# Attention 0 of a two-layer transformer kernel: scores in two 64-row tiles, one ring of three pairs of banks, row sums in the middle of a pair, output projection last

## The chip, the cores and the metric

One Trainium2 chip, all eight cores. Each core works on its own share of the tokens and none waits for another in the part described here. The metric is the device time of the slowest core in microseconds (us), the median of several runs.

## What is computed

Layer 0 is a transformer block on x of 4 x 1024 tokens x 128 channels: layer norm with modulation, attention with 16 heads of 64 channels, a residual, then an expert layer. Layer 1 is a second block with its own attention and experts. The change touches only the attention of layer 0:

```python
qkv = jnp.einsum('bsd,dthe->bsthe', x, w_qkv) + b_qkv
scores = jnp.einsum('bqhe,bkhe->bhqk', q, k) / jnp.sqrt(64)
scores = scores - 1e9 * (1.0 - causal)
weights = jax.nn.softmax(scores, axis=-1)
answers = jnp.einsum('bhqk,bkhe->bqhe', weights, v)
out = jnp.einsum('bqhe,hed->bqd', answers, w_out) + b_out
```

## The kernel before, in words

attention0 works through 4 batches x 8 pairs of heads = 32 slots. The two heads of a pair lie on partitions 0 to 63 and 64 to 127. A slot i attends pair i (scores, exponents, values), prepares pair i + 1 (projections q, k, v, the row maxima) and closes pair i - 1 (row sums, normalization, output projection). Slot -1 only prepares, slot 32 only closes; slot 0 closes nothing and slot 31 prepares nothing.

Scores are computed transposed, keys on partitions, in 12 units (UNITS): a unit is one tile of 128 keys against up to 512 queries (512 columns six times, 384, 256 and 128 twice each; 4608 in all), and eight units have the causal mask added for 128 columns. Each head needs near float32 precision from float16: q and k are split into a high and a low half (L1072 on ScalarE, L1254 on VectorE). Twelve DMA copies per slot, issued by SyncE (L1143 to L1152), set them up so that a score takes two matmuls of full height: [k_high; k_low] x [q; q] (L1013) and [k_high; shift rows] x [q_low; minus the maximum] (L1015), and one of 128 columns for the mask (L1018). The row maxima subtracted come from 12 "max" jobs, each a pair of 64-row matmuls q x k (L955), reduced on VectorE by a masked custom instruction (L1264) or a plain maximum (L1267). The "shift" job (L964) transposes the negated maxima (L1277).

ScalarE takes the exponent (L1116) into `total` for the first two units and into `probs` for the others; GpSimd adds `probs` into `total` (L1217), ten adds for each head. TensorE multiplies the exponents by v in float32 (L1052, 64 columns of the array for each head, two records for each matmul) into the output banks. After the last unit the "sum" job (L996) adds `total` over its partitions on TensorE; VectorE then transposes (L1282), takes eight reciprocals (L1290), transposes them into `inverse` (L1295) and multiplies the output banks by it (L1300, `normed`). "out" (L1003) projects, and VectorE adds the result to xT (L1350).

PSUM has eight banks: one score bank for each head, four "spare" banks that the jobs use in turn, two output banks. A job waits until the job four before it has been read. A score waits for the exponent of the unit before. The order of the work is written out by hand in STEP_JOBS: at step u TensorE does the jobs of that step, then score u + 1, then values u. The sums come first in a slot, and values 0 wait for `normed`. Each engine has its own program in the same order and executes it strictly in that order. background(i) adds a few jobs in some slots (the hidden state of the next batch, gate logits).

Of the kernel before, what the change touches and what calls it, by code (L numbers as in the profile page):

```python
# [14 lines left out]
P = 128  # L15
BATCH = 4
SEQ = 1024
# [51 lines left out]
for _name, _n in (("ident", P), ("mask_strip", CHUNK), ("mask_kq", P), ("place_ctx", 32), ("place_sum", 32), ("prefer", EXPERTS),  # L69
                  ("key_pad", 1), ("head_rows", 4), ("rot_sign", 1)):  # L70
    CONST[_name] = (_at, _n)
    _at += _n
# [34 lines left out]
def constants():  # L107
# [13 lines left out]
    put("mask_kq", np.where(r[:, None] > r[None, :], far, 0.0))  # L121
# [61 lines left out]
def setup(nc, chip, dram):  # L183

    BT = OWN_TILES
    with ExitStack() as ctx:
# [141 lines left out]
        def _(pool):  # L328
# [6 lines left out]
            for par in range(2):  # L335
                for s in range(2):
                    nc.gpsimd.memset(chip.q_low[par][s][PAD_ROWS[s], :], 0.0)
                    link(nc.gpsimd.memset(chip.k_high[par][s][PAD_ROWS[s], :], 0.0))
            for par in range(2):
                for s in range(2):  # L340
                    link(nc.gpsimd.memset(chip.k_high[par][s][PAD_ROWS[s].start:PAD_ROWS[s].start + 1, :], SH))
# [5 lines left out]
            nc.gpsimd.tensor_copy(chip.mask_kq[:], const(chip, "mask_kq"))  # L347
            for b in POOL_BATCHES:
# [381 lines left out]

def both(k, c):

    return [("max", 0, k, c), ("max", 1, k, c)]


STEP_JOBS = [
    [('sum', 0), ('k', 0), ('q', 0), ('k', 1), ('q', 1)],
    [],
    [('v', 0)],
    both(0, 0) + both(1, 0),  # L740
    both(2, 0) + both(4, 0),
    both(3, 0),
    both(5, 0) + [('out', 0)],
    both(6, 0) + both(4, 1),
    both(7, 0) + both(5, 1),
    both(6, 1),
    both(7, 1),
    [('v', 1), ('out', 1), ('shift', 0), ('shift', 1)],
]
LAST_MAX = (7, 1)  # L750


ACT_STEP = {('k', 0): 0, ('k', 1): 0, ('q', 0): 0, ('q', 1): 0}

CLOSING = ("sum", "out")


STEP_OF = {x: u for u, step in enumerate(STEP_JOBS) for x in step}

H_STEP = 10
H_SLOTS = (2, 3)
W_STEP_ACT, W_STEP_DVE = 5, 10
# [25 lines left out]
def slot_jobs(i, close, prepare):  # L790

    steps = [[x for x in step if (close if x[0] in CLOSING else prepare)] for step in STEP_JOBS]
    steps[H_STEP] += background(i)
    number = {}
    for step in steps:
        for x in step:
            number[x] = len(number)
    return steps, number

HIGHS = 4
HIGH_COPIES, LOW_COPIES = 8, 4

PAD_ROWS = [slice(DH0, 2 * DH0), slice(0, DH0)]
BANKS = 4
# [6 lines left out]
class Job:  # L813


    def __init__(self, first, k):
        n = first + k
        self.bank = n % BANKS
        self.before = n // BANKS
        self.done = n + 1  # L820


def attention0(nc, chip):

    SCALE = 1.0 / (float(np.sqrt(DH0)) * WS * WS)
    with ExitStack() as ctx:
# [6 lines left out]
        def two(name, shape, dt):  # L833
            return [[sb(f"{name}{v}{s}", shape, dt) for s in range(2)] for v in range(2)]

        q_twice = two("q_twice", [P, SEQ], F16)
        q_low, k_high, minus_max = chip.q_low, chip.k_high, chip.minus_max
        q_low_pair, k_low_pair = sb("q_low_pair", [P, SEQ], F16), sb("k_low_pair", [P, SEQ], F16)
        k_both = two("k_both", [P, SEQ], F16)
        v = [sb(f"values0_{parity}", [P, SEQ // P, 2, DH0], F32) for parity in range(2)]  # L840
        total = two("total", [P, SEQ], F32)
        probs = two("probs", [P, CHUNK], F32)
        masked = [sb(f"masked{k}", [P, CHUNK], BF16) for k in range(BANKS)]
        q_pair, k_pair = sb("q_pair", [P, SEQ], F16), sb("k_pair", [P, SEQ], F16)
# [11 lines left out]
        compact = [sb(f"compact{c}", [P, CHUNK // 32], F32) for c in range(2)]  # L856
        inverse = [sb(f"inverse{c}", [P, CHUNK], F32) for c in range(2)]
        normed = [sb(f"normed{c}", [P, CHUNK], F32) for c in range(2)]
        scores = [ctx.enter_context(nc.psum_tensor(f"scores{s}", [P, CHUNK], F32)) for s in range(2)]
        spare = [ctx.enter_context(nc.psum_tensor(f"spare{k}", [P, CHUNK], F32)) for k in range(BANKS)]  # L860
        o_psum = [ctx.enter_context(nc.psum_tensor(f"o{c}", [P, CHUNK], F32)) for c in range(2)]
# [8 lines left out]
        high_ready = sem("high_ready")  # L870
        low_ready = sem("low_ready")
        high_placed, low_placed = sem("high_placed"), sem("low_placed")
# [3 lines left out]
        score_ready = [sem(f"score_ready{s}") for s in range(2)]  # L876
        probs_ready = [sem(f"probs_ready{s}") for s in range(2)]
        pv_done = [sem(f"pv_done{s}") for s in range(2)]
        added = [sem(f"added{s}") for s in range(2)]
# [3 lines left out]
        ADDS = NU - 2  # L883
# [9 lines left out]
        OTHER = ROWS0[::-1]  # L893
        SHIFT_AT = [rows.start for rows in OTHER]

# [12 lines left out]

        def whole(run, slot):
            first, last = 0, BATCH * PAIRS - 1  # L910
            for i in range(-1, last + 2):
                close, prepare, attend = i >= 1, i < last, 0 <= i <= last
                slot(i, i % 2, first, close, prepare, attend)
                first += len(slot_jobs(i, close, prepare)[1])

        @block.tensor
        def _(pe):
# [5 lines left out]
            def run_job(x, job, after, i, parity):  # L923
                out = spare[job.bank]
                nxt, n_par = i + 1, 1 - parity

                pe.wait_ge(bank_free[job.bank], job.before)
                if x[0] in ("q", "k"):
                    batch, pair = where(nxt)
                    _, c = x  # L930
# [4 lines left out]
                    ins = product(out[:], weights(0, t, pair), weights(1, t, pair),  # L935
                                  h_tokens(chip.h_high, batch, c * CHUNK, CHUNK), h_tokens(chip.h_low, batch, c * CHUNK, CHUNK))
                elif x[0] == "v":
                    batch, pair = where(nxt)
                    _, c = x
                    wv = [weights(half, 2, pair) for half in range(2)]  # L940
                    for k in range(CHUNK // P):
                        h_high, h_low = (h_tokens(h, batch, c * CHUNK + k * P, P) for h in (chip.h_high, chip.h_low))
                        o = out[:, k * P:(k + 1) * P]
                        pe.matmul(o, h_high, wv[0], start=True, stop=False)
                        pe.matmul(o, h_high, wv[1], start=False, stop=False)
                        ins = pe.matmul(o, h_low, wv[0], start=False, stop=True)  # L946
                elif x[0] == "max":
                    _, s, k, c = x
                    if s == 0:

                        pe.wait_ge(high_ready, HIGHS * (nxt + 1))

                        pe.wait_ge(bank_free[after.bank], after.before)
                    n = min(P * (k + 1) - CHUNK * c, CHUNK)
                    ins = pe.matmul(out[:, 0:n], q_pair[ROWS0[s], k * P:(k + 1) * P], k_pair[ROWS0[s], c * CHUNK:c * CHUNK + n],  # L955
                                    start=True, stop=True)
                elif x[0] == "shift":
                    _, c = x

                    pe.wait_ge(minus_ready, nxt + 1)  # L960
                    for k in range(4):
                        for s in range(2):
                            at = SHIFT_AT[s]
                            ins = pe.matmul(out[at:at + 32, k * P:(k + 1) * P], minus_max[:, s, 4 * c + k, :], chip.ident16[:],  # L964
                                            start=True, stop=True, tile_position=(0, at))
                elif x[0] == "h":
                    _, batch, c = x

                    pe.wait_ge(normed_tokens, 4 * batch)
                    for k in range(CHUNK // P):  # L970
                        tile = (batch - 1) * OWN_TILES + c * (CHUNK // P) + k
                        ins = pe.transpose(out[:, k * P:(k + 1) * P], chip.tokens[:, tile, :], const(chip, "ident"))
                elif x[0] == "gate":

                    pe.wait_ge(gates_scaled, 1)
                    ins = pe.matmul(out[:, 0:BATCH * EXPERTS], chip.mean_ones[:], chip.gate_scaled[:].rearrange("p b e -> p (b e)"), start=True, stop=True)
                elif x[0] == "tokens":
                    _, batch, c = x
                    for k in range(CHUNK // P):
                        ins = pe.transpose(out[:, k * P:(k + 1) * P], tokens(chip.xT, batch, c * CHUNK + k * P, P), const(chip, "ident"))  # L980
                elif x[0] == "raw":
                    _, batch = x

                    pe.wait_ge(gates_centred, 1)
                    for k in range(OWN_TILES):
                        ins = pe.matmul(out[:, k * EXPERTS:(k + 1) * EXPERTS], tokens(chip.xT, batch, k * P, P), gate_centred[:, batch, :],
                                        start=True, stop=True)
                elif x[0] == "sum":
                    for s in range(2):

                        pe.wait_ge(added[s], ADDS * i)
# [1272 lines left out]
```

## Time and profile before

| | us |
|---|---|
| median of 3 runs (1433.21 to 1528.52) | 1435.49 |
| the profiled execution | 1433.32 |
| its span, slowest core | 1431.4 |
| spans of the eight cores | 1426.1 to 1431.4 |
| mean granted TensorE clock, share of 2.4 GHz | 0.962 to 0.966 |

The span runs from the first to the last instruction of a core; the execution's time adds a little around it. Busy times count the length of instructions; matmuls overlap each other, so their starts tell more than their durations. The granted clock is the share of full speed that the throttle let TensorE have.

### The profile page before, as it was taken

The numbers are of one execution on the slowest core, as the hardware profiler recorded it, in microseconds if no ns is written. First come the engines' busy times: TensorE is split into PE (matmuls) and PEld (weight loads), VectorE is DVE, ScalarE is ACT, GpSimd is POOL, SyncE is SP. The second block draws the span as 40 slices with busy tenths as digits, with TensorE's granted clock in tenths as the row PEclk, the third lists the DMA queues.
The fourth block names the chain that finished last, engine by engine and source line by source line (L and its number), as shares of the span: only waits on it lengthen the run. The fifth ranks groups of instructions, "written<-read, shape, count | busy, mean of one in ns | idle before, by whom it ended". The sixth has DMA issues, their size and how long they took to land. (4 is left out here: it accounts for less than half of the span.)

```text
span 1431.4 us, 24435 instructions; the slowest of 8 cores (1426.1 to 1431.4 us)
## 1 busy us (share of the span) xinstructions
PE 1303.5 (91%) x7914; PEld 519.5 (36%) x7914; DVE 1010.7 (71%) x2530; ACT 774.7 (54%) x1508; POOL 829.2 (58%) x884
## 2 busy tenths in 40 slices
PE   2499999999999999999999999999998994699788
PEld 2233344333344433334443333434343431122133
DVE  4667777777777777777767777777636996777245
ACT  2255555655555465555555554555437862277576
POOL 3456666556667555666655666655556861855256
PEclk9799999999999999999999999999998997699979
DMA  7223222233222222211112321111100002111000
GB/s 213 60 68 77 64 52 52 53 72 84 53 53 52 53 53 69 66 45 45 45 46 47 70 62 45 45 46 45 45 1 1 1 1 86 46 32 36 1 1 8
DMA packets 42097, 71.37 MB, mean 50 GB/s; under 512 B 7260, under 2 KB 11612, under 8 KB 41716
## 3 DMA queue, kind: packets, MB, share of 16 engines
q1 hardware_dynamic: 37812, 67.71, 19.3%
q10 hardware_dynamic: 4160, 2.10, 0.6%
q8 instruction: 65, 1.06, 0.3%
q14 instruction: 60, 0.49, 0.1%
HBM read 19.19 MB, written 0.26 MB: 14 GB/s over the span
## 5 line engine op out<-in xcount | busy, mean ns | idle before, releaser
L1217 POOL TENSOR_TENSOR total<-total,probs 128x512 f32<-128x512 f32 (+3 forms) x640 | 582.3, 945 | 397.3 <-PE o L1052 341.2
L1116 ACT ACTIVATE probs<-scores 128x512 f32<-128x512 f32 (+3 forms) x640 | 266.5, 467 | 361.5 <-PE scores L1018 239.3
L1264 DVE CUSTOM_DVE_ANT_0 masked<-spare,consts_sb 128x128 bf16<-128x128 f32 (+3 forms) x512 | 225.1, 487 | 104.2 <-PE spare L955 102.8
L1052 PE MATMUL o<-probs,values 128*64 128x512 f32 (+3 forms) x1280 | 264.0, 491 | 0.0
L1013 PE MATMUL scores<-q_twice,k_both 128*128 128x512 f16 (+3 forms) x768 | 251.5, 332 | 1.9 <-ACTq L1096 0.9
L1015 PE MATMUL scores<-q_low,k_high 128*128 128x512 f16 (+3 forms) x768 | 248.6, 328 | 0.0
L1267 DVE TENSOR_REDUCE maxima<-spare 128x1 f32<-128x512 f32 x256 | 164.7, 685 | 59.1 <-PE spare L955 54.8
L1610 POOL TENSOR_TENSOR hidden_low<-active,hidden_high 128x512 f16<-128x512 f32 x100 | 116.4, 1169 | 37.4 <-ACT hidden_high L1588 30.3
L1013 PEld LDWEIGHTS scores<-q_twice,k_both 128*128 128x128 f16 x768 | 75.2, 98 | 145.1 <-issue 81.0
L955 PE MATMUL spare<-k_pair,q_pair 64*128 64x512 f16 (+3 forms) x768 | 114.5, 333 | 6.7 <-DVE maxima L1267 3.3
L1018 PE MATMUL scores<-mask_kq,identb 128*128 128x128 bf16 x512 | 109.5, 220 | 0.0
L955 PEld LDWEIGHTS spare<-k_pair,q_pair 64*128 64x128 f16 x768 | 31.8, 94 | 173.3 <-issue 155.0
L2107 DVE TENSOR_REDUCE quad_maxima<-wide 128x1 f32<-128x1024 f32 x64 | 75.9, 1220 | 26.2 <-PE wide L1916 26.1
L1052 PEld LDWEIGHTS o<-probs,values 128*64 128x64 f32 x1280 | 63.6, 135 | 70.0 <-issue 60.1
L1091 ACT CAST q_low<-spare 32x512 f16<-32x512 f32 x128 | 73.6, 575 | 27.4 <-PE spare L964 22.8
L1015 PEld LDWEIGHTS scores<-q_low,k_high 128*128 128x128 f16 x768 | 75.7, 99 | 29.2 <-issue 10.5
L1052 PE MATMUL o<-total,values 128*64 128x512 f32 x256 | 70.9, 633 | 13.5 <-DVE normed L1300 13.5
L1596 ACT ACTIVATE active<-hidden,cols 128x512 f32<-128x512 f32 x100 | 68.8, 689 | 24.7 <-PE hidden L1522 19.2
L1986 ACT ACTIVATE probs<-scores 128x512 f32<-128x512 f32 x128 | 69.0, 601 | 21.8 <-PE scores L1961 21.4
L1084 ACT COPY values<-spare 128x512 f32<-128x512 f32 x64 | 37.4, 585 | 66.5 <-PE spare L946 66.5
L1350 DVE SCALAR_TENSOR_TENSOR xT<-spare,mod,xT 128x512 f32<-128x512 f32 x64 | 47.6, 744 | 35.6 <-PE spare L1003 35.4
L1003 PE MATMUL spare<-normed,w_out 128*128 128x512 f32 x128 | 71.0, 638 | 0.5 <-DVE normed L1300 0.5
(304 smaller groups left out, 2160.4 us busy)
## 6 DMA issues: line engine op xcount, KB each, us to landing
q_twice<-q_pair SPq DMA_DIRECT2D x128, 128.0 KB, 2.3
k_both<-k_pair SPq DMA_DIRECT2D x64, 128.0 KB, 2.3
k_high<-k_pair SPq DMA_DIRECT2D x64, 128.0 KB, 2.4
k_both<-k_low_pair SPq DMA_DIRECT2D x64, 128.0 KB, 2.3
q_low<-q_low_pair SPq DMA_DIRECT2D x64, 128.0 KB, 2.3
w_raw<-in_w SPq DMA_DIRECT2D x16, 256.0 KB, 2.9
mlp_raw<-in_up SPq DMA_DIRECT2D x9, 256.0 KB, 2.7
mlp_raw<-in_down SPq DMA_DIRECT2D x9, 256.0 KB, 2.7
```

The lines of the kernel that those rows point to most:

```text
L955: ins = pe.matmul(out[:, 0:n], q_pair[ROWS0[s], k * P:(k + 1) * P], k_pair[ROWS0[s], c * CHUNK:c * CHUNK + n], start=True, stop=True)
L1013: pe.matmul(scores[s][:, 0:n], k_both[parity][s][:, j * P:(j + 1) * P], q_twice[parity][s][:, q0:q0 + n], start=True, stop=False)
L1015: ins = pe.matmul(scores[s][:, 0:n], k_high[parity][s][:, j * P:(j + 1) * P], q_low[parity][s][:, q0:q0 + n], start=False, stop=not diagonal)
L1018: ins = pe.matmul(scores[s][:, 0:P], chip.identb[:], chip.mask_kq[:], start=False, stop=True)
L1052: pe.matmul(o_psum[c][64 * s:64 * s + 64, q0 - c * CHUNK:q0 - c * CHUNK + n], v[parity][:, j, s, :], p, start=(j == 0), stop=(u == LAST_UN ...
L1091: ins = nc.scalar.copy(q_low[n_par][s][rows, c * CHUNK:(c + 1) * CHUNK], src[rows, :])
L1116: nc.scalar.activation(out, scores[s][:, 0:n], ACT.Exp, scale=SCALE).then_inc(probs_ready[s], 1)
L1217: nc.gpsimd.tensor_tensor(acc, acc, probs[u % 2][s][:, 0:n], ALU.add).then_inc(added[s], 1)
L1264: nc.vector.tensor_tensor_reduce(masked[job.bank][:, 0:n], src[:, 0:n], const(chip, "mask_strip")[:, CHUNK - n:], 1.0, LOWEST, ALU.add, AL ...
L1267: nc.vector.tensor_reduce(maxima[:, s, c, k:k + 1], src[:, 0:n], AX_X, ALU.max).then_inc(bank_free[job.bank], 1)
L1610: nc.gpsimd.tensor_tensor(low[t % RING][:], active[t % RING][:], high[t % RING][:], ALU.subtract).then_inc(low_ready, 1)
L2107: nc.vector.tensor_reduce(maxima[:, j, k:k + 1], wide[job.bank][:], AX_X, ALU.max).then_inc(wide_free[job.bank], 1)
```

## The change

- Scores: q and k stay where the projection puts them (`q_high`, `q_low`, `k_high`, `k_low`, both heads, two generations) and nothing is copied. A score is four matmuls of 64 rows for each head: high x high, k_low x q_high, k_high x q_low, and the shift as an outer product with `shift_rows`. The two heads' matmuls stand in pairs on rows 0 to 63 and 64 to 127. The mask is two more pairs, of 64 and of 128 columns. SyncE's twelve copies and three sets of memsets in setup go; GpSimd's setup clears `shift_rows` and copies two more constants.
- Banks: six banks form one ring of three pairs, used in turn by scores and jobs alike; each turn holds both heads (or both halves of 512 columns) and waits for the turn three before it. The two output banks remain. Jobs of two halves (k, q, v, shift, out) and both heads' maxima, exponents and adds become one job or one instruction of up to 1024 columns; only the masked maximum stays one for each head.
- `probs` becomes a ring of four for both heads (before: two for each head).
- Order: ORDER lists scores, values and jobs one by one. The last two values of a pair are moved into the next slot ("earlier"); after them ScalarE copies the output banks into `o_raw`, for which values 0 of the next pair wait; `normed` is now `o_raw` times `inverse`, all of it in SBUF. The sums come after values 2, the output projection at the end of the slot after v and shift.

```diff
-STEP_JOBS = [
-    [('sum', 0), ('k', 0), ('q', 0), ('k', 1), ('q', 1)],
...
-]
+ORDER = [
+    ("k",), ("q",), ("score", 0), ("earlier", 10), ("earlier", 11), ("score", 1), ("max", 7, 0), ("max", 3, 0), ("values", 0),
+    ("score", 2), ("score", 3), ("max", 5, 1), ("values", 1), ("score", 4), ("max", 7, 1), ("max", 0, 0), ("values", 2), ("sum",),
+    ("values", 3), ("max", 1, 0), ("score", 5), ("score", 6), ("max", 2, 0), ("max", 6, 0), ("values", 4), ("values", 5),
+    ("score", 7), ("max", 4, 0), ("score", 8), ("max", 5, 0), ("values", 6), ("values", 7), ("max", 6, 1), ("score", 9),
+    ("score", 10), ("values", 8), ("values", 9), ("max", 4, 1), ("score", 11), ("v",), ("shift",), ("out",),
+]
+WHOLE_BANKS = ("score", "k", "q", "v", "max", "shift", "sum", "out", "h", "gate", "tokens", "raw")
+BANKS = 3
+def turns_of_banks():
+    last = [None] * BANKS
...
+            bank = n % BANKS
...
+            turn = turns[x] = Turn(bank, last[bank], done)
...
+            last[bank] = turn
+            n += 1
...
+            def wait_bank(turn):
+                before = turn.before
...
+                if before.exps:
+                    pe.wait_ge(probs_ready, before.exps)
+                else:
+                    pe.wait_ge(bank_free[turn.bank], before.frees)
...
+                for s, rows in enumerate(ROWS0):
+                    pe.matmul(out[:, s, 0:n], k_high[par][rows, keys], q_high[par][rows, here], start=True, stop=False)
+                for s, rows in enumerate(ROWS0):
+                    pe.matmul(out[:, s, 0:n], k_low[par][rows, keys], q_high[par][rows, here], start=False, stop=False)
+                for s, rows in enumerate(ROWS0):
+                    pe.matmul(out[:, s, 0:n], k_high[par][rows, keys], q_low[par][rows, here], start=False, stop=False)
+                if diagonal:
+                    for s, rows in enumerate(ROWS0):
+                        first = (chip.identb, chip.mask_kq) if s == 0 else (chip.ident_crossed, chip.mask_crossed)
+                        pe.matmul(out[:, s, 0:DH0], first[0][rows, :], first[1][rows, 0:DH0], start=False, stop=False)
+                    for s, rows in enumerate(ROWS0):
+                        second = (chip.ident_crossed, chip.mask_crossed) if s == 0 else (chip.identb, chip.mask_kq)
+                        pe.matmul(out[:, s, 0:P], second[0][rows, :], second[1][rows, :], start=False, stop=False)
...
+                for s, rows in enumerate(ROWS0):
+                    pe.matmul(out[:, s, 0:n], chip.shift_rows[rows, :], shift[par][rows, here], start=False, stop=True).then_inc(score_ready, 1)
...
+                    elif x == ("earlier", NU - 1):
...
+                        nc.scalar.copy(o_raw[:], o_psum[:]).then_inc(o_taken, 1)
...
-            def slot(i, parity, first, close, prepare, attend):
...
-                for s in range(2):
-                    sp.dma_start(k_both[n_par][s][ROWS0[s], :], k_pair[ROWS0[s], :]).then_inc(high_placed, 16)
-                    sp.dma_start(k_high[n_par][s][ROWS0[s], :], k_pair[ROWS0[s], :]).then_inc(high_placed, 16)
...
                 elif x[0] == "sum":
...
+                    dve.wait_ge(job_ready, turn.done)
+                    nc.vector.transpose(turned[:], src[:, 0, :]).then_inc(free, 1)
...
+                            ins = nc.vector.reciprocal(compact[at:at + QUARTER, c, :], sums)
+                    ins.then_inc(compact_ready, 1)
...
+                    nc.vector.transpose(inverse[:].rearrange("p c n -> p (c n)"),
...
+                    dve.wait_ge(o_taken, i)
+                    nc.vector.tensor_tensor(normed[:], o_raw[:], inverse[:], ALU.mult).then_inc(normed_ready, 1)
```

## Rows read from the trace of the kernel before

**Rows 1.** The page's first part: busy us, share of the span, instructions.
```profile
PE 1303.5 (91%) x7914; PEld 519.5 (36%) x7914; DVE 1010.7 (71%) x2530; ACT 774.7 (54%) x1508; POOL 829.2 (58%) x884
```
**Rows 2.** By stretches: PE, PEld, DVE, ACT, POOL busy; clock, DMA share, GB/s.
```profile
400.00:600.00 200.00, 196.67 (x1317) 80.61 (x1316) 151.28 (x406) 111.10 (x229) 118.53 (x134) 0.99 0.23 55
```
**Rows 3.** Timeline of TensorE in one slot: start, us, instruction, [idle before].
```profile
251.42 1.07 PE L996 MATMUL spare<-total,sum_ones 128*32 128x512 f32 x8
252.42 0.39 PE L1013 MATMUL scores<-q_twice,k_both 128*128 128x512 f16 x1
...
257.34 1.08 PE L1052 MATMUL o<-total,values 128*64 128x512 f32 x4 [0.32 <-DVE normed L1300]
...
261.93 0.22 PE L1018 MATMUL scores<-mask_kq,identb 128*128 128x128 bf16 x1
262.08 1.08 PE L1052 MATMUL o<-probs,values 128*64 128x512 f32 x4
263.09 0.34 PE L955 MATMUL spare<-k_pair,q_pair 64*128 64x128 f16 x4
...
267.70 0.39 PE L955 MATMUL spare<-k_pair,q_pair 64*128 64x512 f16 x2
268.03 0.39 PE L1013 MATMUL scores<-q_twice,k_both 128*128 128x512 f16 x1
268.25 0.38 PE L1015 MATMUL scores<-q_low,k_high 128*128 128x512 f16 x1
...
281.76 1.07 PE L996 MATMUL spare<-total,sum_ones 128*32 128x512 f32 x8
```
**Rows 4.** Groups by line and form, ScalarE: busy us, mean ns | idle before.
```profile
L1116 ACT ACTIVATE probs<-scores 128x512 f32<-128x512 f32 x256 | 139.1, 595 | 119.9 <-PE scores L1015 117.1 <-PE scores L1018 2.1 <-POOL total L1217 0.5
L288 ACT ACTIVATE w_qkv<-w_qkv_raw 128x1024 f16<-128x1024 f32 x3 | 2.9, 1039 | 0.0
```
**Rows 5.** The page's DMA issues: KB each, us to landing.
```profile
q_twice<-q_pair SPq DMA_DIRECT2D x128, 128.0 KB, 2.3
```
**Rows 6.** Timeline of GpSimd.
```profile
601.24 13.14 POOL L1217 TENSOR_TENSOR total<-total,probs 128x512 f32<-128x512 f32 x12 [10.41 <-PE o L1052]
```
**Rows 7.** Timeline of VectorE from the sums on, in the slot of rows 3.
```profile
252.56 0.72 DVE L1282 STREAM_TRANSPOSE sums_turned<-spare 128x512 f32<-128x512 f32 x1 [1.26 <-PE spare L996]
253.31 2.07 DVE L1290 RECIPROCAL compact<-sums_turned 32x16 f32<-32x16 f32 x8
255.41 1.30 DVE L1295 STREAM_TRANSPOSE inverse<-compact 128x512 f32<-128x512 f32 x2
256.63 1.25 DVE L1300 TENSOR_TENSOR normed<-o,inverse 128x512 f32<-128x512 f32 x2
257.81 0.73 DVE L1254 SCALAR_TENSOR_TENSOR k_low_pair<-spare,bqk,k_pair 128x512 f16<-128x512 f32 x1
```
**Rows 8.** Timeline of VectorE, the masked maximum of 256 columns.
```profile
604.54 0.42 DVE L1264 CUSTOM_DVE_ANT_0 masked<-spare,consts_sb 128x256 bf16<-128x256 f32 x1
...
604.89 0.42 DVE L1264 CUSTOM_DVE_ANT_0 masked<-spare,consts_sb 128x256 bf16<-128x256 f32 x1
```
**Rows 9.** Two lines of VectorE: duration ns min/median/max, first and last start.
```profile
L1332 DVE TENSOR_TENSOR centred<-centred x6: 691/692/693, 372.7 to 963.1; 128x512 f32<-128x512 f32 x6
L1671 DVE TENSOR_TENSOR y_sb<-y_sb x22: 675/1194/1659, 1158.2 to 1427.3; 128x512 f32<-128x512 f32 x22
```
**Rows 10.** Slot 31: TensorE's timeline, then stretches as in rows 2.
```profile
1032.39 1.98 PE L1052 MATMUL o<-total,values 128*64 128x512 f32 x4 [2.48 <-DVE normed L1300]
...
1032.00:1038.00 6.00, 5.61 (x12) 1.03 (x12) 0.94 (x2) 1.19 (x2) 0.00 (x0) 0.50 0.00 0
1038.60:1050.00 11.40, 11.40 (x58) 3.83 (x55) 0.75 (x1) 5.39 (x11) 11.40 (x11) 1.00 0.01 2
```
**Rows 11.** A stretch of the expert layer, columns as in rows 2.
```profile
1149.00:1152.00 3.00, 0.77 (x8) 0.27 (x7) 2.90 (x5) 1.17 (x2) 2.29 (x2) 1.00 0.01 3
```
**Rows 12.** Groups by line and form, GpSimd in setup.
```profile
L351 POOL TENSOR_TENSOR tokens<-tokens,token_mean 128x1024 f32<-128x1024 f32 x1 | 1.9, 1897 | 24.8 <-DVEq L376 24.8
```

More of the change, by code:

```diff
@@ L787, in background, with slot_order, __init__, freeing @@
     return jobs
[L790 to L806, printed above, removed]
+def slot_order(i, close, prepare, attend):
+    order = []
+    for x in ORDER:
+        if (close if x[0] in CLOSING else prepare if x[0] in PREPARING else attend):
+            order.append(x)
+        if x == H_AFTER:
+            order += background(i)
+    return order
+BANKS = 3
 QUARTER = P // 4
 KEEP_WARM = 20
[L813 to L820, printed above, removed]
+class Turn:
+    def __init__(self, bank, before, done):
+        self.bank, self.before, self.done = bank, before, done
+        self.exps = self.frees = 0
+def freeing(x):
+    return 2 if x[0] == "max" and x[2] == x[1] // 4 else 1
+def turns_of_banks():
+    last = [None] * BANKS
+    frees = [0] * BANKS
+    n = done = 0
+    slots = {}
+    for i in range(-1, BATCH * PAIRS + 1):
+        turns = {}
+        for x in slot_order(i, i >= 1, i < BATCH * PAIRS - 1, 0 <= i < BATCH * PAIRS):
+            if x[0] not in WHOLE_BANKS:
+                continue
+            bank = n % BANKS
+            if x[0] != "score":
+                done += 2 if x[0] == "max" else 1
+            turn = turns[x] = Turn(bank, last[bank], done)
+            if x[0] == "score":
+                turn.exps = NU * i + x[1] + 1
+            else:
+                frees[bank] += freeing(x)
+                turn.frees = frees[bank]
+            last[bank] = turn
+            n += 1
+        slots[i] = turns
+    return slots
 def attention0(nc, chip):
@@ L855, in attention0 @@
         turned = sb("sums_turned", [P, CHUNK], F32)
[L856 to L861, printed above, removed]
+        compact = sb("compact", [P, 2, CHUNK // 32], F32)
+        inverse, normed, o_raw = (sb(name, [P, 2, CHUNK], F32) for name in ("inverse", "normed", "o_raw"))
+        pair_banks = [ctx.enter_context(nc.psum_tensor(f"pair_banks{k}", [P, 2, CHUNK], F32)) for k in range(BANKS)]
+        o_psum = ctx.enter_context(nc.psum_tensor("o", [P, 2, CHUNK], F32))
         job_ready = sem("job_ready")
@@ L875, in attention0 @@
         shift_ready = sem("shift_ready")
[L876 to L879, printed above, removed]
+        score_ready = sem("score_ready")
+        probs_ready = sem("probs_ready")
+        pv_done = sem("pv_done")
+        added = sem("added")
+        o_taken = sem("o_taken")
         compact_ready = sem("compact_ready")
@@ L921, in product @@
                 return pe.matmul(out, high, x_low, start=False, stop=True)
[L923 to L927, printed above, removed]
+            def wait_bank(turn):
+                before = turn.before
+                if before is None:
+                    return
+                if before.exps:
+                    pe.wait_ge(probs_ready, before.exps)
+                else:
+                    pe.wait_ge(bank_free[turn.bank], before.frees)
@@ new lines, in values, with run_job @@
+            def values(i, u):
+                j, c, q0, n, _ = unit(u)
+                pe.wait_ge(probs_ready, NU * i + u + 1)
+                if u == 0 and i:
+                    pe.wait_ge(o_taken, i)
+                for s in range(2):
+                    pe.matmul(o_psum[DH0 * s:DH0 * (s + 1), c, q0 - c * CHUNK:q0 - c * CHUNK + n], v[i % 2][:, j, s, :], probs_of(i, u)[:, s, :],
+                              start=(j == 0), stop=(u == LAST_UNIT[c])).then_inc(pv_done, 1)
+            def run_job(x, turn, i):
+                out = pair_banks[turn.bank]
+                nxt = i + 1
+                batch, pair = where(nxt)
@@ L947, in run_job @@
                 elif x[0] == "max":
[L948 to L953, printed above, removed]
+                    _, k, c = x
+                    par = nxt % 2
+                    pe.wait_ge(high_ready, 2 * (nxt + 1))
                     n = min(P * (k + 1) - CHUNK * c, CHUNK)
-                    ins = pe.matmul(out[:, 0:n], q_pair[ROWS0[s], k * P:(k + 1) * P], k_pair[ROWS0[s], c * CHUNK:c * CHUNK + n],
-                                    start=True, stop=True)
+                    first, ins = (pe.matmul(out[:, s, 0:n], q_high[par][rows, k * P:(k + 1) * P], k_high[par][rows, c * CHUNK:c * CHUNK + n],
+                                            start=True, stop=True) for s, rows in enumerate(ROWS0))
@@ L957, in run_job @@
+                    first.then_inc(job_ready, 1)
                 elif x[0] == "shift":
-                    _, c = x
                     pe.wait_ge(minus_ready, nxt + 1)
[L961 to L965, printed above, removed]
+                    for k in range(SEQ // P):
+                        ins = pe.matmul(out[:, k // 4, (k % 4) * P:(k % 4 + 1) * P], minus_max[:, k, :], chip.ident16[:], start=True, stop=True)
@@ new lines, in slot @@
+            def slot(i, order, turn):
+                for x in order:
+                    if x[0] in WHOLE_BANKS:
+                        wait_bank(turn[x])
+                    if x[0] == "score":
+                        score(i, x[1], turn[x])
+                    elif x[0] == "values":
+                        values(i, x[1])
+                    elif x[0] == "earlier":
+                        values(i - 1, x[1])
+                    else:
+                        run_job(x, turn[x], i)
+                    if x[0] == "sum" and i == BATCH * PAIRS:
+                        for _ in range(KEEP_WARM):
+                            pe.matmul(pair_banks[turn[x].bank][:, 1, :], weights(0, 0, 0), h_tokens(chip.h_high, 0, 0, CHUNK), start=True, stop=True)
@@ L1193, in add_bias, with slot @@
                 nc.gpsimd.tensor_scalar(here, here, 1.0, chip.g_bias[:, 0, batch:batch + 1], ALU.mult, ALU.add).then_inc(bias_added, 1)
-            def slot(i, parity, first, close, prepare, attend):
+            def slot(i, order, turn):
                 if i == -1:
@@ L1268, in run_job @@
-                    if (s, k, c) == (1, *LAST_MAX):
-                        dve.wait_ge(bank_free[earlier.bank], earlier.before + 1)
-                        dve.wait_ge(bank_free[job.bank], job.before + 1)
+                        for s in range(2):
+                            nc.vector.tensor_tensor_reduce(masked[turn.bank][:, s, 0:n], src[:, s, 0:n], const(chip, "mask_strip")[:, CHUNK - n:], 1.0, LOWEST,
+                                                           ALU.add, ALU.max, maxima[:, s, c, k:k + 1]).then_inc(free, 1)
+                    else:
+                        nc.vector.tensor_reduce(maxima[:, :, c, k:k + 1].rearrange("p s k -> p (s k)"), src[:], AX_X, ALU.max).then_inc(free, 1)
@@ L1273, in run_job @@
+                    if x == LAST_MAX:
+                        dve.wait_ge(free, turn.frees)
                         nc.vector.tensor_tensor(maxima[:, :, 0, 4:8], maxima[:, :, 0, 4:8], maxima[:, :, 1, 4:8], ALU.max)\
@@ L1328, in run_job @@
                     nc.vector.tensor_tensor(centred4[:], turned_x, mean4[:].unsqueeze(2).broadcast_to([P, CHUNK // P, CH]), ALU.subtract)\
-                        .then_inc(bank_free[job.bank], 1)
-                    dve.wait_ge(bank_free[job.bank], job.before + 1)
+                        .then_inc(free, 1)
+                    dve.wait_ge(free, turn.frees)
                     link(nc.vector.tensor_tensor(centred4[:], centred4[:], centred4[:], ALU.mult))
```

400 lines of the change are left out of this document (158 added, 242 removed).

## The prediction

> **What bounds the kernel now.** I read the shares of the page first: TensorE is busy for 91% of the span [rows 1]. The table by stretches shows where: between 400 and 600 us, inside attention 0, TensorE has work for 196.7 of 200 us at a granted clock of 0.99, while VectorE has 151, ScalarE 111 and GpSimd 119 [rows 2]. So in this stage time is what TensorE's stream and its few waits cost. Then I read TensorE's timeline over one slot (one pair of heads). The row sums start at 251.42 and again at 281.76 [rows 3], so a slot without background jobs takes 30.34 us. 32 slots have scores.
>
> In that timeline look at starts, not durations. A float16 matmul of 512 columns starts the next one 0.22 us later (268.03, 268.25). The two matmuls of a maximum, one on each half of the rows, take 0.33 us together until work of another tile shape starts (267.70 to 268.03) [rows 3]: the halves run side by side, and the change of shape costs 0.33 - 0.22 = 0.11. The mask of 128 columns at 261.93 gives way to values matmuls 0.15 later, though 128 columns are only a quarter of 0.22: 0.10. I take 0.104 for one change of shape.
>
> **Part 1: fewer changes of shape.** Before, a steady slot has 34 of them: one after the sums, five around values 0 to 2, three in each of the eight steps with maxima (values, maxima, scores, values), four at the end around the shift. After, scores and maxima have one shape (64 rows, 128 columns) and the shift has that of the projections; values often stand in twos. Reading the new order I count 18. 16 x 0.104 = 1.66 us less. Four places where values follow values give back some 0.05 each, +0.20 (an estimate: half a change). The masks go from 16 x 128 columns to 8 x (64 + 128), 512 fewer: -0.22. The wait of values 0 for the normed rows (0.32 idle at 257.34) goes, because ScalarE now copies the output banks first: -0.32. The sum is -2.0 us, a slot of 28.3.
>
> **Part 2: the score stream and the other engines.** Before, scores are two full-height matmuls for each head, 4 x n columns a unit. After, four half-height ones for each head, in pairs: again 4 x n if a pair runs side by side. The maxima do, on this tile shape [rows 3], so I cost this edit at nothing. From below there is no gain, since the columns are the same. From above, 24 pairs of 128 columns or fewer could show weight loads, about 0.05 each (the same half change), 1.2 us; I keep it for the range. ScalarE's exponents of both heads in one instruction save start costs: 0.595 for 512 columns, 1.04 for an activation of 1024 [rows 4]. ScalarE is idle for 44% of the stretch, so this is worth nothing by itself. The twelve DMA copies of a slot go; they landed 2.3 us after issue [rows 5], beside maxima and scores of the slot before their use: nothing. GpSimd adds 512 columns in 13.14 / 12 = 1.10 us [rows 6], so a double add takes 2.2; four probability buffers instead of two give it room.
>
> **Part 3: the sums in the middle and the ring of three.** This decides. VectorE takes its jobs in the order of the list. For the sums it transposes (0.72), takes eight reciprocals (2.07), transposes into the inverse (1.30) and multiplies (1.25): from 252.56 to 257.81, 5.25 us [rows 7]. The next job of VectorE in the new order is maximum (1,0), two masked instructions of 256 columns with a step of 0.35 [rows 8], 0.70. Counted from the start of values 3, that bank is free after 0.13 (VectorE starts at 252.56, TensorE's next work at 252.42) + 5.25 + 0.70 + 0.06 (semaphore, an estimate) = 6.14 us. TensorE's order behind the sums is values 3, maximum (1,0), score 5, score 6, maximum (2,0). Each turn of the ring waits for the turn three before it. Score 6 waits for the sums' own bank, free after the first transpose: no stall. Maximum (2,0) waits for maximum (1,0). Until then TensorE has 1.01 (values of 512 columns with the change, 262.08 to 263.09) + 0.11 (256 columns) + 0.73 (score 5, 4 x 384 columns and mask) + 0.87 (score 6, 4 x 0.216) = 2.72 us. The stall is 3.42 us. Behind the waiting instruction stand maximum (6,0), values 4 and 5 and all later scores, so TensorE can't fill it; ScalarE and GpSimd wait for those scores. Before, the same chain lay beside the first scores and k and q, and only 0.32 of it showed. The other waits of the new ring I walked; each is met with some 0.1 to 1 us to spare.
>
> The stall has two companions. First, normed is now made of two SBUF tensors (copy of the output, inverse) while GpSimd adds. An instruction of VectorE with two SBUF inputs of 512 columns takes 0.69 in one place and between 0.675 and 1.659 in another [rows 9]. From below it adds 0; from above, for 1024 columns, 2 x (1.66 - 0.69) = 1.9. I take 0.5, nearer the undisturbed row.
>
> The Trainium skill, page "SBUF — State Buffer", section "Who interferes with whom", says that a VectorE instruction with two SBUF inputs contends with a GpSimd instruction that reads SBUF, and that the second to issue is held until the first is through. By that rule the term could be a whole double add, 2.2 us instead of 0.5; the spread of the rows just named agrees with it.
>
> Second, the clock. In the last slot, where no k and q lie beside the chain, values 0 started at 1032.39 after 2.48 us of idleness; from 1032 to 1038 the granted clock was 0.50, the lower level of 1.2 GHz, and this unit's values took 1.98 where at full speed they take 1.08 [rows 10, 3]. From 1038.6 it was 1.00 again. So some 6.1 us ran at half speed and 3.05 were lost. Yet from 1149 to 1152 TensorE was busy for 0.77 of 3.00 us only, idle for 2.23, and the clock stayed at 1.00 [rows 11]. So a stall of 3.4 costs between 0 and 3.05 more. It is longer than both, but the clock need not fall in every slot; I take 1.5.
>
> **The sum.** Sums and maxima meet in slots 1 to 30 only. There: -2.0 + 3.42 + 0.5 + 1.5 = +3.42; x 30 = +103. Slots 0 and 31 keep the gain, -4.0, and the last slot loses its 2.48 of idleness and 3.05 of slow clock, -5.5. Setup drops twelve GpSimd memsets, while GpSimd's own work there waits 24.8 us for VectorE [rows 12]: nothing. That is +93 on the profiled execution's 1433.3 (span 1431.4), 1527; the median of the runs is 2 above that execution, but the terms are no finer than 5, and I say **1525 us** against 1435.5.
>
> **Rivals.**
> A (the forecast): the stall, some contention, and a clock that falls in many slots: 1525, own range 1475 to 1585.
> B: the stall comes, but the clock holds and GpSimd doesn't disturb: (-2.0 + 3.42) x 30 - 9.5 = +33, 1468; with a last 0.4 a slot of waits that I did not see go, 1456. The 2.23 us without a fall speak for it, the fall after 2.48 against it.
> C, on the other side: VectorE frees maximum (1,0) before TensorE comes to maximum (2,0). The place is that bank wait. With no stall the time is 1435.5 - 2.0 x 32 - 5.5 = 1366; it is faster than before as long as chain and maximum together take less than 2.72 + 2.0 = 4.7 us. Against it: all twelve instructions of the chain are kept, and the reciprocals alone take 2.07.
> D: the two row halves don't run side by side in scores, so the change does not do what it says. 18432 more columns are 36 x 0.216 = 7.8 us a slot, about 1770. Rows 3 speak against it.
> E: A with the 1.2 us of small pairs: 1561.
>
> **Chances.** A and E 0.62, B 0.22, C with partial forms 0.14, D 0.02. Within 2% (28 us, about what a measurement of this kernel can tell from no change) lie a fifth of B and 0.06 of C's partial forms. So: faster 0.08, same 0.10, slower 0.82. The range reaches from B's low end, 1455, to A with a full loss of clock in every slot and contention of 1 us: (-2.0 + 3.42 + 1.0 + 3.05) x 30 - 9.5 = +155, 1585 with the point's rounding.
>
> **What would show it.** Right: 30 idle stretches of TensorE of 3.4 to 4.5 us before maximum (2,0), put down to VectorE's masked maximum; VectorE then busy with reciprocals and inverse; normed at 1.2 to 2.2 us; slots of 31 to 35 us; a granted clock in attention 0 under 0.97; pairs of scores 0.22 apart; 18 changes of shape. Wrong: no idle stretch there (C), or pairs of 512 columns 0.43 apart at full clock (D). If the stall is there and slots last about 31.8, B was right.

## The result and the profile after

The changed kernel is slower: the ratio to the kernel before is 1.0837, 95% interval 1.0819 to 1.0855, that is 1554 us against 1434. The profiled execution took 1552.45, its span is 1550.6. The median over all four executions, 1622, holds two in which a whole die ran slower; they are left out. The forecast was 1525, range 1455 to 1585.

The table by stretches, columns as in [rows 2], shows that TensorE, which had work for 196.7 us of 200, is no longer full:

```profile
200.00:400.00 200.00, 172.91 (x1508) 73.66 (x1506) 137.73 (x315) 89.81 (x108) 112.25 (x69) 0.96 0.03 9
400.00:600.00 200.00, 176.47 (x1526) 76.69 (x1522) 138.97 (x320) 89.87 (x108) 108.37 (x68) 0.94 0.03 8
600.00:800.00 200.00, 170.02 (x1464) 73.62 (x1466) 136.39 (x299) 82.58 (x100) 103.21 (x60) 0.92 0.00 1
```

It has work for 170 to 176.5 us, and no other engine took over. The waits of TensorE between 200 and 1000 us have one large entry (waiting line, for whom, us in all, times, longest):

```profile
PE pair_banks L1014 <- DVE maxima L1250: 106.4, 23, 5.0
PE pair_banks L1058 <- ACT values L1118: 2.1, 10, 0.2
```

L1014 is the maximum's matmul, L1250 the masked maximum on VectorE. One such wait in the timeline of TensorE, between the sums and the values of unit 5:

```profile
595.25 1.06 PE L1052 MATMUL pair_banks<-total,sum_ones 128*32 128x512 f32 x8
596.25 1.08 PE L985 MATMUL o<-probs,values 128*64 128x512 f32 x4
597.26 0.28 PE L1014 MATMUL pair_banks<-k_high,q_high 64*128 64x256 f16 x2
...
598.55 0.38 PE L963 MATMUL pair_banks<-q_low,k_high 64*128 64x512 f16 x2
598.76 0.38 PE L975 MATMUL pair_banks<-shift,shift_rows 64*128 64x512 f16 x2
604.10 0.93 PE L1014 MATMUL pair_banks<-k_high,q_high 64*128 64x384 f16 x4 [4.96 <-DVE maxima L1250]
604.96 3.25 PE L985 MATMUL o<-probs,values 128*64 128x512 f32 x8
```

The order is the one written out: sums, values 3, maximum (1,0), scores 5 and 6, and then maximum (2,0), 5.34 us after the last start, 5.13 more than the 0.21 of an undisturbed stream. Two things also stand here. The halves run side by side: starts of pairs of 512 columns are 0.21 apart (598.55, 598.76). And the values after the stall are slow. What VectorE did meanwhile, against [rows 7]:

```profile
596.39 0.72 DVE L1266 STREAM_TRANSPOSE sums_turned<-pair_banks 128x512 f32<-128x512 f32 x1 [0.35 <-PE pair_banks L1052]
597.14 2.05 DVE L1274 RECIPROCAL compact<-sums_turned 32x16 f32<-32x16 f32 x8
599.22 1.25 DVE L1278 STREAM_TRANSPOSE inverse<-compact 128x1024 f32<-128x1024 f32 x1
600.50 2.85 DVE L1284 TENSOR_TENSOR normed<-o_raw,inverse 128x1024 f32<-128x1024 f32 x1
603.28 0.41 DVE L1250 CUSTOM_DVE_ANT_0 masked<-pair_banks,consts_sb 128x256 bf16<-128x256 f32 x1
```

6.89 us from the transpose to the masked maximum, where it was 5.25. The whole difference is normed, 2.85 us for 1024 columns. The stretches around it, columns as in [rows 2]:

```profile
592.00:598.90 6.90, 6.90 (x56) 2.11 (x54) 4.91 (x20) 2.61 (x4) 5.57 (x3) 1.00 0.00 0
598.90:601.50 2.60, 0.24 (x4) 0.00 (x0) 2.52 (x4) 1.36 (x2) 2.52 (x2) 1.00 0.00 0
601.60:604.10 2.50, 0.00 (x1) 0.01 (x2) 2.44 (x5) 0.00 (x0) 2.42 (x2) 0.50 0.00 0
604.10:608.30 4.20, 4.20 (x14) 1.10 (x16) 2.18 (x5) 0.00 (x0) 1.47 (x1) 0.50 0.00 0
```

The granted clock falls to 0.50 while TensorE is idle, and 4.2 us of work after the stall run at the lower level of 1.2 GHz. There are 30 such stalls, one in each of slots 1 to 30: 25 of about 4.95 us and five of 3.3 to 3.5, 4.70 on average. The clock fell in 29 of these slots. The one in which it did not, between two row sums, with its stall and its stretch as in [rows 2]:

```profile
285.46 1.06 PE L1052 MATMUL pair_banks<-total,sum_ones 128*32 128x512 f32 x8
292.78 0.55 PE L1014 MATMUL pair_banks<-k_high,q_high 64*128 64x384 f16 x4 [3.43 <-DVE maxima L1250]
285.46:316.66 31.20, 27.77 (x259) 12.15 (x257) 21.86 (x54) 15.05 (x18) 20.14 (x15) 1.00 0.03 10
```

This slot has no background jobs: 31.20 us, of which 3.43 are the stall and 27.8 work at full clock.

### The profile page after: what moved, and what is told of

Same layout as the page of the kernel before. It is cut to its first block and busy times, and to the rows that moved or that the text cites. A ratio compares the mean times of both kernels' runs of the same rounds, so it can differ in the third digit from the quotient of the medians.

```text
span 1550.6 us, 25363 instructions; the slowest of 8 cores (1544.3 to 1550.6 us)
## 1 busy us (share of the span) xinstructions
PE 1286.3 (83%) x9706; PEld 538.1 (35%) x9706; DVE 1024.6 (66%) x2242; ACT 714.6 (46%) x964; POOL 811.6 (52%) x557
## 3 DMA queue, kind: packets, MB, share of 16 engines
q8 instruction: 78, 1.28, 0.3%
## 5 line engine op out<-in xcount | busy, mean ns | idle before, releaser
L1204 POOL TENSOR_TENSOR total<-total,probs 128x1024 f32<-128x1024 f32 (+2 forms) x320 | 575.9, 1800 | 503.7 <-ACT probs L1095 447.4
L1095 ACT ACTIVATE probs<-pair_banks 128x1024 f32<-128x1024 f32 (+2 forms) x320 | 241.5, 769 | 529.6 <-PE pair_banks L975 518.6
L1250 DVE CUSTOM_DVE_ANT_0 masked<-pair_banks,consts_sb 128x256 bf16<-128x256 f32 (+3 forms) x512 | 227.3, 486 | 122.2 <-PE pair_banks L1014 122.2
L1014 PE MATMUL pair_banks<-k_high,q_high 64*128 64x512 f16 (+3 forms) x768 | 123.8, 361 | 148.7 <-DVE maxima L1250 143.3
L1253 DVE TENSOR_REDUCE maxima<-pair_banks 128x2 f32<-128x1024 f32 x128 | 153.9, 1222 | 84.4 <-PE pair_banks L1014 84.2
L959 PE MATMUL pair_banks<-q_high,k_high 64*128 64x512 f16 (+3 forms) x768 | 129.1, 333 | 0.2 <-DVEq L1242 0.2
L985 PEld LDWEIGHTS o<-probs,values 128*64 128x64 f32 x1280 | 80.5, 150 | 140.1 <-issue 129.8
L961 PE MATMUL pair_banks<-q_high,k_low 64*128 64x512 f16 (+3 forms) x768 | 127.1, 328 | 0.0
L963 PE MATMUL pair_banks<-q_low,k_high 64*128 64x512 f16 (+3 forms) x768 | 126.5, 326 | 0.0
L975 PE MATMUL pair_banks<-shift,shift_rows 64*128 64x512 f16 (+3 forms) x768 | 126.3, 326 | 0.0
L1014 PEld LDWEIGHTS pair_banks<-k_high,q_high 64*128 64x128 f16 x768 | 38.2, 95 | 234.0 <-DVE maxima L1250 160.5
L1284 DVE TENSOR_TENSOR normed<-o_raw,inverse 128x1024 f32<-128x1024 f32 x32 | 80.5, 2516 | 1.1
```

The source lines that it names most:

```text
L959: pe.matmul(out[:, s, 0:n], k_high[par][rows, keys], q_high[par][rows, here], start=True, stop=False)
L961: pe.matmul(out[:, s, 0:n], k_low[par][rows, keys], q_high[par][rows, here], start=False, stop=False)
L963: pe.matmul(out[:, s, 0:n], k_high[par][rows, keys], q_low[par][rows, here], start=False, stop=False)
L975: pe.matmul(out[:, s, 0:n], chip.shift_rows[rows, :], shift[par][rows, here], start=False, stop=True).then_inc(score_ready, 1)
L985: pe.matmul(o_psum[DH0 * s:DH0 * (s + 1), c, q0 - c * CHUNK:q0 - c * CHUNK + n], v[i % 2][:, j, s, :], probs_of(i, u)[:, s, :], start=(j = ...
L1014: first, ins = (pe.matmul(out[:, s, 0:n], q_high[par][rows, k * P:(k + 1) * P], k_high[par][rows, c * CHUNK:c * CHUNK + n], start=True, st ...
```

## The experiments

Theory: TensorE waits in the ring of banks for maximum (1,0), which VectorE reads only behind its undivided chain; GpSimd's adds lengthen the chain; the idleness costs clock on top. Rivals: the score stream in 64-row tiles, or the ring of three as such, costs the time; or VectorE's total work does. All seven kernels below start from the changed one; its 1554 us is what they are compared with. A ratio, where one is given, is to the kernel before, which ran beside them.

### e1_split: the same work, the chain cut into four

```diff
-                    for c in range(2):
-                        for at in range(0, P, QUARTER):
...
+                    reciprocals(0)
...
+            PARTS = {("max", 6, 0): "reciprocals", ("max", 5, 0): "inverse", ("max", 4, 1): "normed"}
...
+                    if x in PARTS and ("sum",) in turn:
+                        later_part(PARTS[x], i)
```

> Same instructions and the same order on TensorE; only VectorE's chain for the sums is cut into four pieces: transpose and four reciprocals at the sums, four reciprocals after maximum (6,0), the inverse after maximum (5,0), normed after maximum (4,1). My theory (maximum (2,0) waits for the bank of maximum (1,0), which VectorE reads only behind the whole chain): the 30 idle stretches of 5.0 us go, smaller waits of 1 to 2 us a slot appear around maximum (4,1), shift and out, the granted clock is back above 0.95, 1554 falls to 1390 to 1440. Rival (the ring of three pairs as such, or the half-height score matmuls, cost the time): the waits move to other turns of the ring and the time stays over 1500.

Measured: 1409.1 us, ratio to before 0.982 (0.974 to 0.990), so faster than the kernel before, though whether by 2% is not settled; granted clock 0.962 to 0.966. Slots without background jobs take 29.7 us. Waits of TensorE between 200 and 1000 us:

```profile
PE pair_banks L1014 <- DVE maxima L1250: 19.3, 27, 0.7
PE pair_banks L1058 <- DVE normed L1337: 17.9, 24, 1.0
```

Not one instruction of TensorE was changed, and 145 us went. What is left is 0.71 before maximum (4,1), behind the inverse, and on average 0.75 before the projection, which waits for normed. That excludes the score stream and the ring of three as what costs the time, as both are unchanged.

### e2_dummies: TensorE kept busy in the stall

```diff
+                    if x == ("max", 2, 0) and ("sum",) in turn:
+                        nearby = turn["max", 6, 0]
+                        wait_bank(nearby)
+                        for _ in range(18):
+                            pe.matmul(pair_banks[nearby.bank][:, 0, :], weights(0, 0, 0), chip.w_qkv[:, 0, 0:CHUNK], start=True, stop=True)
```

> TensorE streams 18 matmuls of 512 columns (3.9 us, result unused, overwritten by maximum (6,0)) in the stall before maximum (2,0), into a bank that is free by then. If the clock falls because TensorE is idle there, it stays at 1.00 through attention 0 and the time drops by what the clock costs: a slot of 34.6 less 28.3 of work and 5.1 of stall leaves 1.2, so about -36, 1518. Rival (the clock costs nothing, the rest of the slot is a longer stream): 1554 within 5. If the falls come from elsewhere, the clock stays at 0.92.

Measured: 1507 us, 47 less by adding work that nobody uses (ratio to before 1.049, 1.041 to 1.057). Timeline of TensorE, and the stretch from 200 to 1000 us, which showed a clock of 0.94 before:

```profile
608.56 4.06 PE L1067 MATMUL pair_banks<-w_qkv 128*128 128x512 f16 x18 [0.15 <-ACT probs L1100]
613.37 0.55 PE L1014 MATMUL pair_banks<-k_high,q_high 64*128 64x384 f16 x4 [0.75 <-DVE maxima L1255]
```

```profile
200.00:1000.00 800.00, 779.51 (x6703) 341.36 (x6699) 576.09 (x1298) 362.52 (x429) 447.21 (x264) 1.00 0.02 5
```

Maximum (2,0) still comes when VectorE lets it. normed still averages 2.52 us, so the gain is the clock's: 47 / 30 = 1.56 us a slot. The interval of the ratio leaves that number loose, by some 0.4. The length of the slots says it more closely. These are the row sums of slot 1 and of slot 31, 30 slots apart, in the kernel before, the changed kernel and this one:

```profile
98.06 1.06 PE L996 MATMUL spare<-total,sum_ones 128*32 128x512 f32 x8
...
1026.47 1.07 PE L996 MATMUL spare<-total,sum_ones 128*32 128x512 f32 x8
```

```profile
110.72 1.06 PE L1052 MATMUL pair_banks<-total,sum_ones 128*32 128x512 f32 x8
...
1153.33 1.06 PE L1052 MATMUL pair_banks<-total,sum_ones 128*32 128x512 f32 x8
```

```profile
108.59 1.07 PE L1052 MATMUL pair_banks<-total,sum_ones 128*32 128x512 f32 x8
...
1101.05 1.06 PE L1052 MATMUL pair_banks<-total,sum_ones 128*32 128x512 f32 x8
```

A slot takes 30.95 us before, 34.75 with the change and 33.08 with the unused matmuls. The clock costs 1.67 us a slot.

### e3_thin_adds: GpSimd's adds made short

```diff
-                    acc = total[i % 2][:, :, q0:q0 + n]
-                    nc.gpsimd.tensor_tensor(acc, acc, probs_of(i, u), ALU.add).then_inc(added, 1)
+                    acc = total[i % 2][:, :, q0:q0 + 8]
+                    nc.gpsimd.tensor_tensor(acc, acc, probs_of(i, u)[:, :, 0:8], ALU.add).then_inc(added, 1)
```

> GpSimd's adds take only 8 columns of each head, so the row sums are incomplete; every wait stays. If GpSimd's adds hold up normed (2.85 us instead of 1.23), normed takes 1.23 to 1.3, the stall falls from 5.1 to 3.5 and the time by 1.6 x 30 = 48 and some clock, to 1490 to 1510. Rival (normed is slow by itself, as o_raw and inverse both come from SBUF): normed stays at 2.85 and the time at 1554.

Measured: 1497.4 us. The group of normed in the changed kernel and then in this one (busy us, mean ns; of the changed one also the shortest, median and longest in ns):

```profile
L1284 DVE TENSOR_TENSOR normed<-o_raw,inverse 128x1024 f32<-128x1024 f32 x32 | 80.5, 2516 | 1.1
...
L1284 DVE TENSOR_TENSOR normed<-o_raw,inverse x32: 1225/2849/2862, 116.0 to 1175.5; 128x1024 f32<-128x1024 f32 x32
```

```profile
L1284 DVE TENSOR_TENSOR normed<-o_raw,inverse 128x1024 f32<-128x1024 f32 x32 | 40.0, 1251 | 1.1
```

Its waits at maximum (2,0) are 80.5 us in 24 times (3.35 each) instead of 106.4 in 23 (4.63). The operands still lie in SBUF, so it was the adds that doubled normed. How, the timelines of GpSimd and VectorE show. In the changed kernel an add of 768 columns begins at 600.48, just before normed at 600.50; the next add is the last line of the first fence. The second fence is normed in the slot of the short stall, the third is from e1_split:

```profile
600.48 1.80 POOL L1204 TENSOR_TENSOR total<-total,probs 128x768 f32<-128x768 f32 x1
602.35 3.21 POOL L1204 TENSOR_TENSOR total<-total,probs 128x1024 f32<-128x1024 f32 x1
```

```profile
288.61 2.35 POOL L1204 TENSOR_TENSOR total<-total,probs 128x1024 f32<-128x1024 f32 x1
290.70 1.33 DVE L1284 TENSOR_TENSOR normed<-o_raw,inverse 128x1024 f32<-128x1024 f32 x1
```

```profile
301.66 0.74 POOL L1204 TENSOR_TENSOR total<-total,probs 128x256 f32<-128x256 f32 x1
301.72 1.76 DVE L1337 TENSOR_TENSOR normed<-o_raw,inverse 128x1024 f32<-128x1024 f32 x1
```

The adds end at 602.28, 290.96 and 302.40, and normed ends 1.07, 1.07 and 1.08 us later. It waits for the add that was running when it began, however long that one still takes, and then needs its own time. GpSimd pays too: the add that begins inside normed takes 3.21 instead of 2.35.

### e4_twice_reciprocals: the chain lengthened

```diff
+                            nc.vector.reciprocal(compact_extra[at:at + QUARTER, c, :], sums).then_inc(extra_done, 1)
+                    dve.wait_ge(extra_done, 8 * i)
```

> Eight more reciprocals, of the same inputs into an unused tile, ahead of the eight: VectorE's chain is 2.0 to 2.5 us longer. If the chain holds TensorE one for one, 30 slots get 2.1 longer: +63, and at most 20 more by the clock, 1615 to 1640. Rival (VectorE's chain is not what TensorE waits for, or only in part): less than +30.

Measured: 1644 us, 90 more, just above the expected range. The wait before maximum (2,0) is the first line; the clock from 200 to 1000 us fell from 0.94 to 0.91, the second:

```profile
PE pair_banks L1016 <- DVE maxima L1252: 147.0, 21, 7.4
```

```profile
200.00:1000.00 800.00, 650.77 (x5608) 279.07 (x5608) 554.32 (x1315) 323.60 (x386) 386.89 (x240) 0.91 0.02 5
```

7.00 instead of 4.63 each: 2.37 x 30 = 71 of the 90 are the chain, which holds TensorE nearly one for one (eight reciprocals take 2.05 and their waits some tenths). The other 19 are left for the clock; that share was not measured by itself.

### e5_sums_first: the chain whole, but at the start of the slot

```diff
-("earlier", 11), ("score", 1),
+("earlier", 11), ("sum",), ("score", 1),
...
-("values", 2), ("sum",),
+("values", 2),
```

> The sums stand right behind the last values of the pair before, near the slot's start as in the kernel before, VectorE's chain is whole again. GpSimd does not add before values 1, so normed should take 1.25. Theory (an undivided chain between two maxima holds the ring wherever it stands): the stall moves to score 3, which waits for the bank of maximum (7,0): 0.13 + 5.3 + 1.22 + 0.06 = 6.7 us after the sums, less score 1, two maxima, values 0 and score 2 (about 3.5), 3.2 us, and some 0.3 more at maximum (5,1): 3.5 instead of 5.1, time 1490 to 1515. Rival (the middle of the pair is what is wrong): no stall, under 1420.

Measured: ratio 1.0536 (1.0481 to 1.0591), 1510 us. normed takes 1.225, GpSimd being idle then. The stall stands where it was expected, before the first matmul of score 3:

```profile
598.90 1.06 PE L1052 MATMUL pair_banks<-total,sum_ones 128*32 128x512 f32 x8
606.57 0.39 PE L959 MATMUL pair_banks<-q_high,k_high 64*128 64x512 f16 x2 [3.22 <-DVE maxima L1253]
```

The middle of the pair is thus not what is wrong. The stall is 3.22 us here and 3.35 in the middle once the adds are short (e3_thin_adds), so what the middle adds to it is the contention. The time is 13 us above that of e3_thin_adds all the same; waits of 0.5 us before the shift, ten of them between 200 and 1000 us, are part of it, the rest I can't account for.

### e6_swap: maximum (1,0) ahead of the sums

```diff
-("values", 2), ("sum",),
-    ("values", 3), ("max", 1, 0),
+("values", 2), ("max", 1, 0), ("sum",),
+    ("values", 3),
```

> Only maximum (1,0) is moved ahead of the sums. Theory: the bank behind the chain is now that of maximum (2,0), and TensorE first does maximum (6,0), values 4 and 5 and score 7: the stall goes from maximum (2,0) to maximum (4,0), about 2.7 us, and a second of about 1.0 stands before score 8. 3.7 instead of 5.1 in two pieces, less clock lost: 1490 to 1515. Rival (TensorE waits for VectorE's total work, not for one bank): the same 1554.

Measured: ratio 1.0548 (1.0523 to 1.0573), 1512 us. Two stalls a slot, in the places named; waits between 200 and 1000 us:

```profile
PE pair_banks L1014 <- DVE maxima L1250: 49.3, 24, 2.5
PE pair_banks L959 <- DVE maxima L1253: 17.2, 24, 0.7
```

VectorE's work is the same as in the changed kernel, yet the time is 42 us less, so it is the order on one bank that counts and not VectorE's total. The stalls are shorter than expected, 2.05 and 0.72 us; against 4.70 that is 1.9 us a slot or 58 us in all, of which 42 came. Where the other 16 went stays open.

### f1_early_sum: the version to keep

e1_split with the sums before score 4 and the pieces nearer the idle places of VectorE:

```diff
+            PARTS = {("max", 0, 0): "reciprocals", ("max", 6, 0): "inverse", ("max", 4, 1): "normed"}
...
-("values", 1), ("score", 4), ("max", 7, 1), ("max", 0, 0), ("values", 2), ("sum",),
+("values", 1), ("sum",), ("score", 4), ("max", 7, 1), ("max", 0, 0), ("values", 2),
```

> A version meant to be fastest: chain in four pieces as in e1_split, but the sums before score 4, reciprocals at the sums and behind maximum (0,0), the inverse behind maximum (6,0), normed behind maximum (4,1). The wait of 0.72 before maximum (4,1) should fall to under 0.3, that of out for normed (0.45) stays, one change of shape fewer: 29.1 us a slot instead of 29.7, 1409 falls to 1385 to 1395. Rival (VectorE has no slack left, pieces only push the wait on): 1405 or more.

Measured: ratio 0.9728 (0.9703 to 0.9754), 1394 us by it against 1433.4: faster than both kernels. Slots without background take 28.9 to 29.2 us. The wait before maximum (4,1) is gone; a new one of 0.5 stands before maximum (2,0), behind the second four reciprocals, which I had not foreseen:

```profile
PE pair_banks L1014 <- DVE maxima L1250: 13.8, 27, 0.5
PE pair_banks L1058 <- DVE normed L1337: 9.4, 15, 1.0
```

## Why the prediction was right, and where its sizes were off

The direction and the mechanism held, and the experiments show them; the middle of the forecast was 29 us too low. Four sizes were off, and one of them the other way, so that the forecast came this close is partly luck.

- **Changes of shape and small terms, -2.0 a slot: too small.** The changes of shape were counted rightly, 34 before and 18 after in the trace of every steady slot. But the slot from 285.46 us has 27.8 us of work against a predicted 28.3, and the one of [rows 3] had 30.3: some 2.5 or 2.6 less, not 2.0. e1_split takes 29.7 with 1.46 us of waits, f1_early_sum 28.9 to 29.2 with 0.5 to 1, which leaves 28.0 to 28.4. The single terms were not tried apart.
- **Score stream, 0.** Pairs start 0.21 to 0.22 apart. The 1.2 us kept for small pairs did not come: pairs of 128 columns start 0.06 apart (score 9: 611.66, 611.72 on the timeline below). Rivals D and E fall.

```profile
611.66 0.22 PE L959 MATMUL pair_banks<-q_high,k_high 64*128 64x128 f16 x2
611.72 0.22 PE L961 MATMUL pair_banks<-q_high,k_low 64*128 64x128 f16 x2
611.78 0.22 PE L963 MATMUL pair_banks<-q_low,k_high 64*128 64x128 f16 x2
```

- **The stall from the chain, 3.42.** Where GpSimd is quiet the wait is 3.35 (e3_thin_adds). Right, and in the place named.
- **Contention on normed, 0.5: this term was mis-sized.** normed averaged 2.52 instead of 1.25, 1.27 more, and 1.6 more in most slots; the mean stall of 4.70 is 1.28 above 3.42. I had chosen the end near the undisturbed row [rows 9]; the row measured beside a busy GpSimd was the nearer case, because the sums in the middle put the chain just where GpSimd adds without a break. The Trainium skill, page "SBUF — State Buffer", section "Who interferes with whom", says that the two contend and that the order of issue decides which of them is blocked. The trace agrees: normed waits out the 1.8 us that are left of an add of 768 columns, where the prediction had named up to 2.2 by that rule.
- **The clock, 1.5.** e2_dummies gives 1.56 by the times and 1.67 by the slots. Right in size, but luck: it was only the middle of two rows, and the clock fell in 29 of 30 slots, where the prediction had it hold in some.
- **Both ends of the stage, -9.5: wrong.** Slots 1 to 30 are 30 x 3.81 = 114 us longer. The spans differ by 119, so everything else came to +5. One piece was overlooked: the last row sums now wait 3.60 us for GpSimd's adds, where they waited 0.29. Some 9 us lie outside the stage: from its first maximum to the end of its last projection attention 0 took 1011.9 us before and 1122.4 now. The rest is not traced to its causes.

```profile
1170.27 1.06 PE L1052 MATMUL pair_banks<-total,sum_ones 128*32 128x512 f32 x8 [3.60 <-POOL total L1204]
```

- **The sum.** A slot was to grow by 3.42 us and grew by 3.81: -2.56 + 4.70 + 1.67. Against the forecast, contention is 23 us more in 30 slots, the clock 5 more, the gain 17 more, and the ends are 14 to 15 off. That makes 26 of the 29; the rest is rounding and the median in place of one execution.
- **The signs.** 30 stalls in the place named, 18 changes of shape, pairs 0.22 apart and a clock under 0.97 came. Stalls of 3.4 to 4.5 us and normed at 1.2 to 2.2 did not: 4.95 and 2.85 in most slots. Both misses are the contention. Slots of 31 to 35 us came where there are no background jobs; with them they reached 37.4.
- **Rivals.** B needed a clock that holds and no contention; only one slot of 30 had both, or nearly. C needed the chain to be shorter or divided; that is what e1_split and f1_early_sum make of it, and they reach 1409 and 1394, not the 1366 of a slot without any wait.

## What to carry to other kernels

When several kinds of work share a ring of banks, look at what the consumer does between two reads of the ring. Here an undivided chain of 5 to 7 us on the reader stalled the producer for all of it but the work of the turns in between, and cutting the same chain into pieces among the reads took 145 us off. Price an idle stretch of TensorE with the clock it loses, here 1.6 us on top of 4.7. And when a VectorE instruction with two SBUF inputs is moved, look at what GpSimd does at the new place: here the whole rest of the add under way was added to it.

## What the runs showed of the hardware

Regular idle stretches of 3.3 to 5 us lowered the granted clock over attention 0 to 0.92 to 0.96, and filling them with unused matmuls gave 47 us back. The changed kernel's clock held in one slot of 30, with a stall of 3.43 us, and fell in others with stalls as short. A VectorE multiplication of 1024 columns from two SBUF tensors took 1.22 to 1.25 us with GpSimd quiet or making short adds. Beside long adds it ended 1.07 to 1.09 us after the end of the add that was running at its start, which made 1.33, 1.76 or 2.85 of it; the adds of 1024 columns themselves averaged 2.52. Pairs of 64-row tiles kept pace down to 128 columns, with two weight loads for each pair.
